# Two changes of phase in an eight-core layer kernel: who stores composed weights, when the next phase's rows are loaded, and in which pieces a composition factor is gathered

## The chip, the cores and the metric

The kernel runs on all eight cores of one Trainium2 chip. Each core computes one element of the batch, with no exchange between cores. The metric is the device time in microseconds of the slowest core. A core has TensorE (PE, the matmuls), VectorE (DVE), ScalarE (ACT), GpSimd (POOL), SyncE (SP, which only issues transfers here) and 16 DMA engines that all queues share.

## The reference, cut to what matters

For every row of x (4096 rows of 1024 numbers per core):

```python
h   = layernorm(x)                                     # outer sandwich
x0  = h; hh = layernorm(h)
v, o, gates = hh@Wv, sigmoid(hh@Wo), hh@Wf, hh@Wi      # gated running sum over the sequence
xb  = x0 + o * attn(v, gates)
m   = leaky(layernorm(xb)@W1 + b1)**2                  # 1024 -> 3072
y   = xb + m@W2 + b2                                   # 3072 -> 1024
x1  = x + layernorm(y)
# second layer, its two weights composed from 32 of 256 low-rank experts of rank 64:
W1c = sum_k w_k * A1[k] @ B1[k]                        # 1024 x 4096
W2c = sum_k w_k * A2[k] @ B2[k]                        # 4096 x 1024
out = x1 + layernorm(gelu(layernorm(x1)@W1c) @ W2c)
```

## The kernel before, in words

The kernel is written with one instruction list for each engine and semaphores between them; the order on each engine and each queue is fixed by hand. It has four stages.

**Stage 1** is a loop over 32 tiles of 128 rows (`for k in range(NT)`): projections for v and o (line 541), the gated running sum, and xb stored to a scratch in DRAM. In between TensorE composes W1c: `compose(j)`, 64 units of 16 matmuls (line 616), of which 47 are in the loop and 17 after it. A unit multiplies the first factor (`resw`) with gathered blocks of the second (`blk`, two buffers, one megabyte for each of four gathers). ScalarE copies each finished unit out of PSUM to a 128x512 buffer `wst` (`evac`, line 1106), and SP stores it to the scratch `w1c_scr` (`store_pair`, lines 269 to 272).

**The change to stage 2** starts when the loop ends. Eight pieces of W1 (128x3072, 1536 KB each) are loaded by SP into two buffers `w1st` (lines 338, 339, 349). ScalarE scales each into `w1a_b` (line 1172) and evacuates two composed units after each; VectorE accumulates each into `accw` (lines 997, 1000), from which a bias is made (`hib`, `lob`, lines 1004 and 1008; matmuls at lines 725, 726). In the same passes the first rows of the next phase are loaded (`load_xa`, line 280), normalized (line 1154) and transposed by a DMA (`cols_of_h2`, line 287). POOL loads W2 in six pieces (lines 493, 497), the last four when all 64 units are composed. SP then waits for the last store of a composed pair, loads the row `b2bc` (line 359) and the residual rows `xr` and `xo` (lines 293, 298); POOL adds `b2bc` to the first two `xr` (`add_b2`, line 460) and only then goes on to the reciprocal roots of the next rows (lines 423, 425).

**Stage 2** is a loop over 8 groups of 512 rows: `up` (line 700, 24 units), then `down` for four tiles (line 715), with residual and two normalizations for each tile (`residual`, `stream`, `norm_y`, `norm_x1`).

**The change to stage 3** lies in the last group. When the last `up` is done, POOL gathers the factor B2 in 16 pieces of 128x1024 (`gather_b2`, line 450, four buffers) and the first two blocks of A2 (`gather_a2`, line 454, four gathers for each), between its work for the last tiles. ScalarE scales the 16 pieces into `resw2` (line 1212), four after the norms of each tile.

**Stage 3** composes W2c in 64 units of 16 matmuls (line 744) into four PSUM banks; ScalarE evacuates them (line 1219), and in its own order this stands behind the two norms of the last tile. Unit j reuses a bank after unit j-4 is evacuated:

```python
if j >= 4:
    e.wait_ge(s_ce2, j - 3)
```

SP loads W1c back (line 389) once everything of stage 2 is stored. **Stage 4** is the second layer itself (lines 760 and 771), TensorE without gaps.

Of the kernel before, what the change touches and what calls it, by code (L numbers as in the profile page):

```python
# [6 lines left out]
F32 = mybir.dt.float32  # L7
# [12 lines left out]
NG = 8  # L20
# [29 lines left out]
def build_program():  # L50
# [20 lines left out]
    b2t_d = din("b2t", [NEXP * 16, 4 * D])  # L71
# [75 lines left out]
    wst = [arena(f"wst{p}", 512, BF16, 196 + p) for p in range(4)]  # L147
# [27 lines left out]
    stg2 = [arena(f"stgb{p}", D, F32, 136 + 4 * p) for p in range(4)]  # L175
# [78 lines left out]
    with nc.Block() as block:  # L254
        @block.sync
        def _(e):
# [11 lines left out]
            def store_pair(p):  # L268
                e.wait_ge(s_cev, 2 * p + 2)
                o = 2 * (p % 2)  # L270
                e.dma_start(w1c_d[:, 2 * p * 512:(2 * p + 1) * 512], wst[o]).then_inc(s_cst2[p % 2], 16)
                e.dma_start(w1c_d[:, (2 * p + 1) * 512:(2 * p + 2) * 512], wst[o + 1]).then_inc(s_cst2[p % 2], 16)

# [51 lines left out]
            done = 0  # L325
            for k in range(NT):
# [4 lines left out]
                while 2 * done + 2 <= COMP0[k + 1]:  # L331
                    store_pair(done)
                    done += 1
# [20 lines left out]
            while done < 32:  # L354
                store_pair(done)
                done += 1
# [30 lines left out]
            e.wait_ge(s_r2, 16)  # L387
# [25 lines left out]
        def _(e):  # L413
# [33 lines left out]
            def gather_b2(q):  # L447
                if q >= 4:
                    e.wait_ge(s_r2, q - 3)
                e.indirect_dma_start(stg2[q % 4], None, b2t_d, bass.IndirectOffsetOnAxis(idxu[:, 1:2], 0),  # L450
                                     element_offset=q * 1024).then_inc(s_stg2[q % 4], 16)
# [33 lines left out]
            h2 = 0  # L485
            for j in range(48, 56):
                gather_after(j)
                if j % 2 == 1:
                    rstd1(mv2[h2 % 2], s_var2, h2 + 1, s_rs2)
                    h2 += 1  # L490
# [8 lines left out]
            e.wait_ge(s_b2, 16)  # L499
            for u in range(2):  # L500
                add_b2(u)
            for g in range(NG):
# [4 lines left out]
                for i in range(4):  # L507
                    u = 4 * (g + 1) + i
                    if u < NT:
                        rstd1(mv2[u % 2], s_var2, u + 1, s_rs2)  # L510
                if g == NG - 1:
                    e.wait_ge(s_f1, 24 * NG)
                for i in range(4):
                    u = 4 * g + i
                    if g == NG - 1:
                        for q in range(4 * i, 4 * i + 4):
                            gather_b2(q)
# [5 lines left out]
                    if g == NG - 1:  # L523
                        gather_a2(0, i)
# [12 lines left out]
        def _(e):  # L537
# [198 lines left out]
            e.wait_ge(s_r2, 16)  # L736
            for j in range(64):
                n, fb, h = j // 8, j // 2, j % 2
# [4 lines left out]
                for q in range(16):  # L743
                    mm = e.matmul(fcb[j % 4], blk2[n % 2][:, q * 512 + (fb % 4) * 128:q * 512 + (fb % 4 + 1) * 128],  # L744
                                  resw2[:, q * 1024 + h * 512:q * 1024 + (h + 1) * 512],
# [316 lines left out]
        def _(a):  # L1062
# [117 lines left out]
            while j < 64:  # L1180
                evac(j)
                j += 1
            a.wait_ge(s_b1p, 1)
            for g in range(NG):
# [19 lines left out]
                for i in range(4):  # L1204
# [4 lines left out]
                    if g == NG - 1:  # L1209
                        for q in range(4 * i, 4 * i + 4):  # L1210
# [89 lines left out]
```

## Time and profile before

| | |
|---|---|
| median of 3 runs | 2541.54 us (2537.09, 2541.54, 2684.61) |
| profiled execution | 2536.47 us, span of its slowest core 2534.9 us |
| spans of the 8 cores | 2518.4 to 2534.9 us |
| TensorE busy | 2321.9 us, 92% of the span |
| DVE, ACT, POOL busy | 36%, 31%, 15% |
| DMA | 265.35 MB, mean 105 GB/s |

The slowest core is core 5, and rows without a core's name are of it. In the page's slices TensorE is full almost everywhere but at three places: the start, the tenth to twelfth slice (about 600 to 735 us) and the twenty-second and twenty-third (about 1390 to 1415 us). In the last two the DMA engines are full. In the rows "idle" in square brackets is how long the engine had been idle before the instruction, and who ended it.

### The profile page before, as it was taken

What the parts mean: (1) busy time and instruction counts of PE and PEld (TensorE: products, weight loads), DVE (VectorE), ACT (ScalarE), POOL (GpSimd) and SP (SyncE); (2) the same over time, 40 slices, a digit from 0 to 9 for tenths busy, and PEclk for the clock granted to TensorE, in tenths of its full rate; (3) what the DMA queues carried; (4) which work ended last, traced back from release to release, by engine and by line L of the source; (5) the groups of instructions that cost most, each with busy time, mean ns of one, the idle gap of its engine ahead of it and who ended that gap; (6) DMA issues with size and microseconds to landing.
All of it is one profiled execution on the core that took longest, in us unless ns stands there. A gap on an engine that the chain in (4) does not pass through costs nothing.

```text
span 2534.9 us, 30832 instructions; the slowest of 8 cores (2518.4 to 2534.9 us)
## 1 busy us (share of the span) xinstructions
PE 2321.9 (92%) x10828; PEld 1049.6 (41%) x10828; DVE 910.7 (36%) x1552; ACT 774.0 (31%) x1043; POOL 376.5 (15%) x460
## 2 busy tenths in 40 slices
PE   1658999998679999999998699999999999999998
PEld 1223444443234444444443244444444444444443
DVE  4555666654445666556764100001011010100101
ACT  3353333322443345334533211221221312222130
POOL 1230121101112223322223211000000000000000
PEclk9778999999889999999999799999999999999999
DMA  7485554537974434543335943301111121111101
GB/s 180 115 205 123 131 125 123 117 86 181 256 154 137 127 110 127 139 132 109 105 117 157 263 95 67 83 17 67 34 50 51 34 75 26 67 34 50 40 28 50
DMA packets 173481, 265.35 MB, mean 105 GB/s; under 512 B 108433, under 2 KB 116625, under 8 KB 171281
## 3 DMA queue, kind: packets, MB, share of 16 engines
q1 hardware_dynamic: 156338, 206.74, 28.0%
q0 software_dynamic: 16992, 56.63, 12.1%
q8 instruction: 90, 1.47, 0.2%
q14 instruction: 61, 0.50, 0.1%
HBM read 210.90 MB, written 67.11 MB: 110 GB/s over the span
## 4 chain that ended last, share of the span: by engine, by line
PE 84%; DMA 7%; DVE 2%; issue 2%; SPq 1%; ACT 1%; POOL 1%; DVEq 0%; ACTq 0%; POOLq 0%
PE psC L760 9%; PE psB L771 9%; PE psA L771 9%; PE psD L616 7%; PE psA L715 6%; PE psC L700 6%; PE psB L715 6%; PE psC L744 4%; PE psE L760 4%; PE psD L760 4%; PE psA L541 4%; PE psB L541 4%; PE psE L700 3%; PE psD L700 3%; PE psE L744 2%; PE psD L744 2%
## 5 line engine op out<-in xcount | busy, mean ns | idle before, releaser
L780 DVE BATCH_NORM_STATS2 st<-psA 128x6 f32<-128x512 f32 x16 | 11.2, 699 | 792.4 <-PE psA L771 792.4
L760 PE MATMUL psC<-xnT,w1c_b 128*128 128x512 bf16 x1024 | 231.5, 379 | 1.2 <-ACT w2c_b L1219 1.2
L771 PE MATMUL psA<-w2c_b,gT 128*128 128x512 bf16 x1024 | 223.6, 379 | 0.0
L771 PE MATMUL psB<-w2c_b,gT 128*128 128x512 bf16 x1024 | 223.6, 379 | 0.0
L616 PE MATMUL psD<-blk,resw 128*128 128x512 bf16 x848 | 207.3, 401 | 12.9 <-ACT wst L1106 12.9
L423 POOL TENSOR_TENSOR mva<-mva,powc 128x1 f32<-128x1 f32 x64 | 48.3, 755 | 1082.5 <-DVE mva L797 1082.5
L700 PE MATMUL psC<-h2T,w1a_b 128*128 128x512 bf16 x768 | 175.2, 381 | 0.0
L715 PE MATMUL psB<-w2a_b,mT 128*128 128x512 bf16 x768 | 168.4, 379 | 0.0
L715 PE MATMUL psA<-w2a_b,mT 128*128 128x512 bf16 x768 | 168.4, 379 | 0.0
L1038 DVE SCALAR_TENSOR_TENSOR prel<-prel 128x512 f32<-128x512 f32 x192 | 132.1, 707 | 79.2 <-ACT prel L1198 79.2
L760 PEld LDWEIGHTS psC<-xnT,w1c_b 128*128 128x128 bf16 x1024 | 100.1, 98 | 122.2 <-issue 1.6
L771 PEld LDWEIGHTS psB<-w2c_b,gT 128*128 128x128 bf16 x1024 | 100.3, 98 | 120.7
L771 PEld LDWEIGHTS psA<-w2c_b,gT 128*128 128x128 bf16 x1024 | 100.1, 98 | 120.9
L744 PE MATMUL psC<-resw,blkb 128*128 128x512 bf16 x512 | 115.6, 385 | 28.9 <-DMA blkb<-a2t,idxu 28.9
L1236 ACT ACTIVATE gT<-psC 128x512 bf16<-128x512 f32 x128 | 76.3, 597 | 211.6 <-PE psC L760 211.6
L616 PEld LDWEIGHTS psD<-blk,resw 128*128 128x128 bf16 x848 | 86.9, 103 | 124.1 <-issue 35.2
L541 PE MATMUL psA<-wv_b,hT 128*128 128x512 bf16 x512 | 126.6, 404 | 0.0
L760 PE MATMUL psD<-xnT,w1c_b 128*128 128x512 bf16 x512 | 120.9, 379 | 0.0
L760 PE MATMUL psE<-xnT,w1c_b 128*128 128x512 bf16 x512 | 120.9, 379 | 0.0
L541 PE MATMUL psB<-wo_b,hT 128*128 128x512 bf16 x512 | 117.6, 384 | 0.0
L700 PEld LDWEIGHTS psC<-h2T,w1a_b 128*128 128x128 bf16 x768 | 75.5, 98 | 91.7 <-issue 3.7
L715 PEld LDWEIGHTS psB<-w2a_b,mT 128*128 128x128 bf16 x768 | 75.2, 98 | 90.6
(182 smaller groups left out, 2811.8 us busy)
## 6 DMA issues: line engine op xcount, KB each, us to landing
xs<-x SPq DMA_DIRECT2D x32, 512.0 KB, 4.0
xb_scr<-xs SPq DMA_DIRECT2D x32, 512.0 KB, 3.9
xa<-xb_scr SPq DMA_DIRECT2D x32, 512.0 KB, 4.2
xr<-xb_scr SPq DMA_DIRECT2D x32, 512.0 KB, 3.6
xo<-x SPq DMA_DIRECT2D x32, 512.0 KB, 4.4
x_scr<-x SPq DMA_DIRECT2D x32, 512.0 KB
x1r<-x_scr SPq DMA_DIRECT2D x32, 512.0 KB, 4.1
out<-fo SPq DMA_DIRECT2D x32, 512.0 KB, 2.9
```

The lines of the kernel that those rows point to most:

```text
L423: e.tensor_tensor(m[:, 3:4], m[:, 2:3], powc[:, 0:1], op=ALU.pow).then_inc(*po.up())
L541: mm = e.matmul(ps[:, n * 512:(n + 1) * 512], hT[t % 6][:, c * 128:(c + 1) * 128], w[:, c * 1024 + n * 512:c * 1024 + (n + 1) * 512], star ...
L616: mm = e.matmul(cbank(j), resw[:, q * 1024 + i * 128:q * 1024 + (i + 1) * 128], blk[n % 2][:, q * 512:(q + 1) * 512], start=(q == 0), stop ...
L700: mm = e.matmul(fcb[j % 4], w1a_b[:, c * HA + fb * 128:c * HA + (fb + 1) * 128], h2T[g % 2][:, c * 512:(c + 1) * 512], start=(c == 0), sto ...
L715: mm = e.matmul(psAB[u % 2][:, n * 512:(n + 1) * 512], mT[:, fb * 512 + i * 128:fb * 512 + (i + 1) * 128], w2a_b[:, fb * 1024 + n * 512:fb ...
L744: mm = e.matmul(fcb[j % 4], blk2[n % 2][:, q * 512 + (fb % 4) * 128:q * 512 + (fb % 4 + 1) * 128], resw2[:, q * 1024 + h * 512:q * 1024 + ...
L760: mm = e.matmul(fcb[j % 4], w1c_b[:, o:o + 128], xnT[g % 2][:, c * 512:(c + 1) * 512], start=(c == 0), stop=(c == 7))
L771: mm = e.matmul(psAB[u % 2][:, n * 512:(n + 1) * 512], gT[:, fb * 512 + i * 128:fb * 512 + (i + 1) * 128], w2c_b[:, fb * 1024 + n * 512:fb ...
L780: v.bn_stats(st[p][:, 0:6], src[:, 0:512]).then_inc(*dv.up())
L1038: v.scalar_tensor_tensor(pr, pr, 0.01, pr, op0=ALU.mult, op1=ALU.max).then_inc(s_lk, 1)
L1236: a.activation(gT[:, fb * 512:(fb + 1) * 512], fcb[i % 4], AF.Gelu_apprx_tanh).then_inc(s_ge, 1)
```

## The change

Three things are changed.

1. ScalarE issues the stores of composed pairs: one 128x1024 buffer and one transfer for each pair in place of two 128x512. `store_pair(p - 1)` comes after the evacuation of unit 2p.
2. The first three `load_xa` are issued in step 29 of the loop instead of after the loop; the load of `b2bc` comes after those of `xr` and `xo`; POOL adds `b2bc` after the four reciprocal roots of the next group; two of these roots' waits move behind the gathers.
3. B2 is gathered in 8 pieces of 128x2048, laid out so that pieces 0 to 3 are the left half of the output columns and pieces 4 to 7 the right half. The first four and the first block of A2 are issued at once. Units of stage 3 do four left halves, then four right halves, of each block of A2. The wait for all 16 pieces becomes one for 4 before unit 0 and one for 8 before unit 4. The second block of A2 is gathered only after all 8 pieces are scaled, since its buffer lies over the pieces' buffers.

```diff
@@ SP
             for k in range(NT):
...
-                while 2 * done + 2 <= COMP0[k + 1]:
-                    store_pair(done)
-                    done += 1
+                if k == 29:
+                    for u in range(3):
+                        load_xa(u)
...
-            for u in range(3):
-                load_xa(u)
...
             for c in range(2, 8):
-                store_pair(done)
-                done += 1
...
-            for p in range(2):
-                e.wait_ge(s_cst2[p], 32 * 16)
-            e.dma_start(b2bc, b2a_d.partition_broadcast(128)).then_inc(s_b2, 16)
             e.wait_ge(s_w1s, 8)
             e.wait_ge(s_w1a, 8)
             for u in range(2):
                 load_xr(u)
                 load_xo(u)
+            for p in range(2):
+                e.wait_ge(s_cst2[p], 16 * 16)
+            e.dma_start(b2bc, b2a_d.partition_broadcast(128)).then_inc(s_b2, 16)
...
-            e.wait_ge(s_r2, 16)
+            e.wait_ge(s_r2, 8)
@@ POOL
-            e.wait_ge(s_b2, 16)
-            for u in range(2):
-                add_b2(u)
             for g in range(NG):
...
+                if g == 0:
+                    e.wait_ge(s_b2, 16)
+                    for u in range(2):
+                        add_b2(u)
                 if g == NG - 1:
                     e.wait_ge(s_f1, 24 * NG)
+                    for q in range(4):
+                        gather_b2(q)
+                    for i in range(4):
+                        gather_a2(0, i)
                 for i in range(4):
                     u = 4 * g + i
-                    if g == NG - 1:
-                        for q in range(4 * i, 4 * i + 4):
-                            gather_b2(q)
+                    if g == NG - 1 and i in (1, 2):
+                        gather_b2(2 * i + 2)
+                        gather_b2(2 * i + 3)
...
-                    if g == NG - 1:
-                        gather_a2(0, i)
+            e.wait_ge(s_r2, 8)
             for i in range(4):
                 gather_a2(1, i)
@@ PE
-            e.wait_ge(s_r2, 16)
             for j in range(64):
-                n, fb, h = j // 8, j // 2, j % 2
+                n, fb, h = j // 8, 4 * (j // 8) + j % 4, (j % 8) // 4
+                if j in (0, 4):
+                    e.wait_ge(s_r2, j + 4)
@@ ACT
+            def store_pair(p):
+                a.wait_ge(s_cev, 2 * p + 2)
+                a.dma_start(w1c_d[:, p * 1024:(p + 1) * 1024], wst[p % 2]).then_inc(s_cst2[p % 2], 16)
+
             def evac(j):
                 a.wait_ge(s_cmm, j + 1)
-                p = j // 2
-                if p >= 2 and j % 2 == 0:
-                    a.wait_ge(s_cst2[p % 2], 32 * (p // 2))
-                a.activation(wst[j % 4], cbank(j), AF.Copy).then_inc(s_cev, 1)
+                p, h = j // 2, j % 2
+                if p >= 2 and h == 0:
+                    a.wait_ge(s_cst2[p % 2], 16 * (p // 2))
+                a.activation(wst[p % 2][:, h * 512:(h + 1) * 512], cbank(j), AF.Copy).then_inc(s_cev, 1)
+                if p >= 1 and h == 0:
+                    store_pair(p - 1)
...
-                        for q in range(4 * i, 4 * i + 4):
+                        for q in ((0, 1, 2, 3), (4, 5), (6, 7), ())[i]:
                             a.wait_ge(s_stg2[q % 4], 16 * (q // 4 + 1))
-                            a.activation(resw2[:, q * 1024:(q + 1) * 1024], stg2[q % 4], AF.Copy,
+                            a.activation(resw2[:, q * 2048:(q + 1) * 2048], stg2[q % 4], AF.Copy,
                                          scale=sw[:, 1:2]).then_inc(s_r2, 1)
```

## Rows read from the trace of the kernel before

**Rows 1.** What TensorE waited for: total us, times, longest us.
```profile
PE psC L744 <- DMA blkb<-a2t,idxu: 28.9, 1, 28.9
PE psE L700 <- ACT prel L1198: 13.7, 1, 13.7
PE psD L616 <- ACT wst L1106: 12.9, 3, 11.4
PE psA L616 <- ACT wst L1106: 10.6, 2, 8.5
```

**Rows 2.** Window: us and busy (instructions) by engine, granted clock, DMA share, GB/s.
```profile
604.50:700.40 95.90, 66.41 (x319) 28.83 (x320) 38.26 (x27) 36.39 (x29) 16.32 (x18) 0.86 0.98 249
```

**Rows 3.** Timeline of TensorE: start, us, instruction, count, idle before.
```profile
604.49 3.61 PE L616 MATMUL psD<-blk,resw 128*128 128x512 bf16 x16 [0.89 <-ACT wst L1106]
734.90 3.31 PE L700 MATMUL psE<-h2T,w1a_b 128*128 128x512 bf16 x8 [13.72 <-ACT prel L1198]
758.77 10.52 PE L715 MATMUL psA<-w2a_b,mT 128*128 128x512 bf16 x48
```

**Rows 4.** Timeline of ScalarE at the first change of phase.
```profile
636.05 0.60 ACT L1106 ACTIVATE wst<-psD 128x512 bf16<-128x512 f32 x1 [16.21 <-DMA w1c_scr<-wst]
641.66 2.86 ACT L1172 ACTIVATE w1a_b<-w1st,cst_sb 128x3072 bf16<-128x3072 f32 x1 [5.01 <-DMA w1st<-w1a]
690.34 2.85 ACT L1172 ACTIVATE w1a_b<-w1st,cst_sb 128x3072 bf16<-128x3072 f32 x1 [3.15 <-DMA w1st<-w1a]
732.94 1.24 ACT L1154 ACTIVATE h2row<-xa,mva 128x1024 bf16<-128x1024 f32 x1 [17.75 <-POOL mva L425]
```

**Rows 5.** Timelines of SP and POOL there.
```profile
607.04 3.31 SPq L280 DMA_DIRECT2D xa<-xb_scr  x3
...
668.35 0.92 SPq L271 DMA_DIRECT2D w1c_scr<-wst  x1
669.32 1.64 SPq L272 DMA_DIRECT2D w1c_scr<-wst  x1
...
673.30 12.53 SPq L287 DMA_TRANSPOSE h2T<-h2row  x1
...
692.81 4.40 POOL L497 DMA_DIRECT2D w2a_b<-w2a  x4 [29.95 <-PE psA L616]
...
729.51 2.34 POOL L460 TENSOR_TENSOR xr<-xr,b2bc 128x1024 f32<-128x1024 f32 x1 [4.17 <-DMA xr<-xb_scr]
```

**Rows 6.** The tile wst, 590 to 720 us: its stores, issue to landing.
```profile
DMA to landing us min/median/max: 1.8/9.6/22.0
```

**Rows 7.** Timeline of TensorE on core 1.
```profile
727.56 2.56 PE L700 MATMUL psE<-h2T,w1a_b 128*128 128x512 bf16 x8 [3.15 <-ACT prel L1198]
...
751.69 10.52 PE L715 MATMUL psA<-w2a_b,mT 128*128 128x512 bf16 x48
```

**Rows 8.** Windows as in group 2, around and inside stage 3.
```profile
1345.00:1360.00 15.00, 15.00 (x71) 6.79 (x70) 4.26 (x7) 1.21 (x2) 4.99 (x6) 1.00 0.45 141
1500.00:1600.00 100.00, 100.00 (x465) 45.34 (x464) 0.00 (x0) 17.32 (x29) 15.02 (x16) 1.00 0.46 85
```

**Rows 9.** Timeline of TensorE at the second change of phase.
```profile
1415.47 9.53 PE L744 MATMUL psC<-resw,blkb 128*128 128x512 bf16 x32 [28.94 <-DMA blkb<-a2t,idxu]
```

**Rows 10.** Timeline of ScalarE there.
```profile
1367.23 4.25 ACT L1212 ACTIVATE resw<-stgb,sw 128x1024 bf16<-128x1024 f32 x4
...
1414.05 1.22 ACT L1159 ACTIVATE yb<-yb,mvb 128x1024 f32<-128x1024 f32 x1
...
1421.64 0.60 ACT L1219 ACTIVATE w2c_b<-psC 128x512 bf16<-128x512 f32 x1 [0.36 <-PE psC L744]
```

**Rows 11.** Timeline of POOL there.
```profile
1381.29 2.36 POOL L460 TENSOR_TENSOR xr<-xr,b2bc 128x1024 f32<-128x1024 f32 x1
...
1405.03 0.94 POOL L454 DMA_INDIRECT blkb<-a2t,idxu  x1 [0.27 <-issue]
...
1410.83 0.59 POOL L423 TENSOR_TENSOR mvb<-mvb,powc 128x1 f32<-128x1 f32 x1
```

More of the change, by code:

```diff
@@ L70, in build_program @@
     a1t_d = din("a1t", [NEXP * 16, 4 * D])
-    b2t_d = din("b2t", [NEXP * 16, 4 * D])
+    b2t_d = din("b2t", [2 * NEXP * 16, 2048])
     b1t_d = din("b1t", [8 * NEXP * 16, 2048])
@@ L146, in build_program @@
     osc = arena("osc", 128, F32, 83.25)
-    wst = [arena(f"wst{p}", 512, BF16, 196 + p) for p in range(4)]
+    wst = [arena(f"wst{p}", 1024, BF16, 196 + 2 * p) for p in range(2)]
     hT3 = [t.rearrange("p (c t) -> p c t", c=8) for t in hT]
@@ L174, in build_program @@
     blk2 = [arena(f"blkb{p}", 8192, BF16, (32, 120)[p]) for p in range(2)]
-    stg2 = [arena(f"stgb{p}", D, F32, 136 + 4 * p) for p in range(4)]
+    stg2 = [arena(f"stgb{p}", 2048, F32, 120 + 8 * p) for p in range(4)]
     w2c_b = arena("w2c_b", 32 * D, BF16, 48)
@@ L266, in cols_of_h @@
                 e.dma_start_transpose(hT3[t % 6], hrow[t % 3]).then_inc(s_hT[t % 6], 16)
[L268 to L272, printed above, removed]
             def load_xa(u):
@@ L324, in _ @@
             load_x(7)
-            done = 0
             for k in range(NT):
@@ L353, in _ @@
             e.wait_ge(s_xst[4], 16 * 4)
-            while done < 32:
-                store_pair(done)
-                done += 1
-            for p in range(2):
-                e.wait_ge(s_cst2[p], 32 * 16)
-            e.dma_start(b2bc, b2a_d.partition_broadcast(128)).then_inc(s_b2, 16)
             e.wait_ge(s_w1s, 8)
@@ L449, in gather_b2 @@
                     e.wait_ge(s_r2, q - 3)
+                h, i = q // 4, q % 4
                 e.indirect_dma_start(stg2[q % 4], None, b2t_d, bass.IndirectOffsetOnAxis(idxu[:, 1:2], 0),
-                                     element_offset=q * 1024).then_inc(s_stg2[q % 4], 16)
+                                     element_offset=(h * 4096 + i) * 2048).then_inc(s_stg2[q % 4], 16)
             def gather_a2(n, i):
@@ L484, in _ @@
                 gather_after(j)
-            h2 = 0
-            for j in range(48, 56):
+            for j in range(max(NLOOP, 48), 52):
                 gather_after(j)
-                if j % 2 == 1:
-                    rstd1(mv2[h2 % 2], s_var2, h2 + 1, s_rs2)
-                    h2 += 1
+            for u in range(4):
+                rstd1(mv2[u % 2], s_var2, u + 1, s_rs2)
             e.wait_ge(s_cmm, 56)
@@ L744, in _ @@
                     mm = e.matmul(fcb[j % 4], blk2[n % 2][:, q * 512 + (fb % 4) * 128:q * 512 + (fb % 4 + 1) * 128],
-                                  resw2[:, q * 1024 + h * 512:q * 1024 + (h + 1) * 512],
+                                  resw2[:, h * 8192 + q * 512:h * 8192 + (q + 1) * 512],
                                   start=(q == 0), stop=(q == 15))
@@ L1182, in _ @@
                 j += 1
+            store_pair(31)
             a.wait_ge(s_b1p, 1)
@@ L1216, in _ @@
             for j in range(64):
-                fb, h = j // 2, j % 2
+                fb, h = 4 * (j // 8) + j % 4, (j % 8) // 4
                 a.wait_ge(s_cm2, j + 1)
@@ L1272, in by_chunk @@
     def by_chunk(t):
-        return np.ascontiguousarray(t.reshape(NEXP * 16, 4, 8, 512).transpose(2, 0, 1, 3).reshape(8 * NEXP * 16, 2048))
+        n = t.shape[-1] // 512
+        return np.ascontiguousarray(t.reshape(NEXP * 16, 4, n, 512).transpose(2, 0, 1, 3).reshape(n * NEXP * 16, 2048))
     return {
@@ L1284, in _host_common @@
         "a1t": np.ascontiguousarray(g("L0_ffn_fc1_A").transpose(0, 2, 1).reshape(NEXP * 16, 4 * D)),
-        "b2t": g("L0_ffn_fc2_B").reshape(NEXP * 16, 4 * D),
+        "b2t": by_chunk(g("L0_ffn_fc2_B")),
         "b1t": by_chunk(g("L0_ffn_fc1_B")),
```

## The prediction

> **What bounds the kernel now.** I read the busy shares first: TensorE is busy 92% of the span, so only its gaps can be won. The list of what it waited for puts the gaps that this change can reach at 28.9 + 13.7 + 12.9 + 10.6 = 66.1 us [rows 1]. The windows then show where they lie: in the first change of phase TensorE works 66.4 of 95.9 us and the DMA engines are 98% busy [rows 2]. So the first place is bound by transfers at 249 GB/s, not by an order alone, while the second place is one idle stretch of 28.9 us before unit 0 of stage 3 [rows 9].
>
> **First place, what is taken out.** (a) The stall of 13.72 us in `up(0)` [rows 3] is ScalarE waiting 17.75 us for the roots of row tile 4 [rows 4]. POOL owed them but stood at `add_b2`, whose second addition began at 729.51 [rows 5], behind `b2bc`, behind the last store of a pair. With the additions moved behind the roots this wait is gone, and so is the slow restart: eight matmuls took 3.31 us, against 8 x 0.219 = 1.75 us by the row of 48 in 10.52 [rows 3]. Gain on core 5: 13.7 + 1.5 = 15.2 us, and `down(0)` starts at 743.6. But the time is the slowest core's. Core 1 lost only 3.15 us and about 0.8 of restart there, and starts `down(0)` at 751.69, so without the stall at 747.7 [rows 7]. The slowest core so gains 758.8 - 747.7 = 11 us. The additions themselves, 2 x 2.34 us [rows 5], then lie beside `up` and are due only when the first `down` ends, 10 us after 743.
>
> (b) The last piece of W1 is scaled at 690.34 [rows 4]; bias and `up(0)` hang on it. Three loads of 512 KB [rows 5] leave the saturated stretch: 1.57 MB at 249 GB/s is 6.3 us. In the loop, with DMA half idle, I cost them at nothing; were that cover gone, the same 6.3 us. SP also no longer issues stores ahead of the seventh piece (0.92 + 1.64 = 2.6 us for the pair ahead of it [rows 5]). Against it: ScalarE's waits for landed stores (16.21 us before 636.05 [rows 4] is the longest) held back the last units. The last one needs only the evacuations of the seventh pass, so without them I put it some 15 us earlier, so POOL issues the four last loads of W2 (692.81 now [rows 5]) while the last W1 piece and the transposes still travel. I take 4 us back. Net 6.3 + 2.6 - 4 = 5 us. The bounds: nothing (the waits give only compose time, which W1 hides) and 10 us. The 23.5 us of compose stalls [rows 1] are otherwise no gain: evacuations follow the W1 pieces in ScalarE's order. First place together: 11 + 5 = 16 us, between 8 and 26.
>
> ScalarE pays one issue for each pair. SP spent up to 1.64 us on one [rows 5]; ScalarE is 38% busy in that stretch [rows 2], so that is hidden, and in the loop too. What is late next is the landing: evacuation of 2p waits for store p-2, which now leaves one unit later. A pass over one W1 piece takes (690.34 - 641.66)/5 = 9.7 us [rows 4], and stores took 9.6 us in the median and 22.0 at most [rows 6], standing behind 1.5 MB pieces in SP's queue. On another queue I expect them under 9.7.
>
> What the row shows is 9.6 us of landing behind a long queue [rows 6]. The Trainium skill, in "DMA: Bandwidth & Descriptors", section "Queues, rings and completion order", has a DMA engine alternate between its queues by packets, but lets a transfer complete only after that engine's earlier writes in all queues; by it the stores would not get below what is in flight. Were they to stay at, say, 12 us, each of six passes would be 2.3 us longer and the sum 14 us smaller. No row here shows two such queues together.
>
> **Second place.** The last `down` ends at 1415.47 - 28.94 = 1386.5 [rows 9], and the last `up` four times 10.36 us [rows 3] earlier, at 1345. Four old pieces of 512 KB took 0.45 x 15 = 6.8 us of all DMA engines [rows 8], so a new one of 1 MB takes 3.4. A gather of A2 takes 0.46 x 100 / 16 = 2.9 [rows 8]. Four of each are 25 us from 1348, and some 5 for the rows of the last tiles: landed by 1380, under the `down` of the last tiles. ScalarE scales a new piece in about 1.96 us (4.25 / 4 = 1.06 for 1024 columns [rows 10], 2.86 for 3072 [rows 4], so 0.90 for each further 1024): four from 1367.2 [rows 10] end at 1375. Unit 0 so starts at 1386.5 and the wait of 28.9 us is gone, with 9.53 - 32 x 0.215 = 2.6 us of slow restart [rows 8, 9].
>
> **But most of the gap comes back at unit 4.** It needs pieces 4 to 7, and it needs bank 0 evacuated. Pieces 6 and 7 are issued after POOL's addition for row tile 31, which ends at 1383.7 [rows 11], so by 1386. They land about 9 us later (the 1 MB gather of 1405.03 fed unit 0 at 1415.47, 10.4 [rows 9, 11]). ScalarE has them scaled by 1398. POOL then issues four gathers, 1.2 us each, to 1403, and only then the last tile's roots. From that root (1410.83 [rows 11]) to the end of the first evacuation (1421.64 + 0.60 [rows 10]) it took 11.4 us, of which ScalarE spent 2.0 on late pieces (it began `norm_y` at 1414.05, two after the root was ready). 9.4 us remain: norm, addition, statistics, root, norm, evacuation. Bank 0 is free at 1412.4. TensorE has done units 0 to 3 by 1386.5 + 4 x 3.45 = 1400.3 (16 x 0.215 for a unit [rows 8]) and waits 12 us, with 1.5 us of slow restart. Before, this chain was hidden under units 0 to 3. Bounds: 8 us if the pieces land at once; 17 if each step behind them is 1 us later and pieces land after 13. The second A2 block, issued by 1403, is due at 1427, 24 us for 12 of DMA work: nothing. The third block, issued at 1428 beside 8 MB of W1c loads, is due at 1455.5; 1 us for that (0 to 4). Gain: 28.9 + 2.6 - 12 - 1.5 - 1 = 17 us, between 10 and 22.
>
> **Sum.** 16 + 17 = 33 us from the profiled 2536.5 (span 2534.9 and 1.6 around it): 2503.5. The median of the runs stands 5 us above the profiled execution; I take 2505.
>
> **Rivals.**
> - Nothing is given back at unit 4: 31.5 us there, 2536.5 - 16 - 31.5 = 2489. For it: the change waits only for 8 pieces. Against it: the order of ScalarE, by which the evacuation stands behind two norms. Chance 0.08. A first place that gives its 26 and a second that gives 22 also end here, at 2488.5: 0.08.
> - The first place stays bound by transfers: the W2 loads admitted earlier push the last W1 piece and the transposes (12.53 us of issue already [rows 5]) back, and only 4 us are left: 2536.5 - 4 - 17 = 2515.5. The 98% share speaks for it. Chance 0.2.
> - Slower: stores on ScalarE's queue land late. If they take 22.0 us [rows 6], each of six passes over W1 lasts 22 in place of 9.7: 74 us more, against 33 won, 2577.5. It decides from 9.7 + 33/6 = 15 us of landing. The median of 9.6 speaks against it. Chance 0.04, a third of it over 2%.
> - The change doesn't do what it says, the first eight gathers land after 1386.5 and unit 0 still waits 20 us: the chain to bank 0 goes on meanwhile, so little is lost, 2508. Chance 0.05.
> - My forecast: 0.55, own range 2494 to 2516.
>
> **Numbers.** 80% range 2486 to 2522: from the both-full case to the transfer-bound one with its own spread. 2% is 51 us, about what a measurement here can tell from no change; below 2490.7 lie the first rival's cases, 0.16, and over 2592 0.02.
>
> **What would show it.** (1) No wait at line 700 for ScalarE, POOL's line 460 after the roots. (2) Last scaling of W1 5 us earlier relative to the first tail unit; if not, (b) is wrong. (3) Unit 0 at line 744 right behind line 715. (4) A wait of about 12 us at line 744 released by line 1219, not by a gather. (5) Landing of wst stores under 10 us and no idle time of ScalarE on them. A wait of TensorE on A2 after unit 8, or scaling of pieces held by DMA past 1400, would break the sum.

## The result and the profile after

The changed kernel takes 2526.3 us in the median of its runs (lowest 2522.8), the kernel before 2542.4 us on the same chips. The ratio is 0.9937 with a 95% interval of 0.9925 to 0.9950: 16 us faster, 0.6%. The medians have all runs in them; the ratio leaves out those in which the cores of a die show a lower granted clock, up to 17% longer. The prediction was 2505 us, a gain of 33 to 37 us, with a range of 2486 to 2522. It was wrong on the size: half of the gain did not come.

The profiled execution has spans of 2503.6 to 2521.5 us; its slowest core is core 7, and rows without a core's name are of it. The spread of the cores is mostly a spread of when their stage 1 ends (597 to 612 us here, 595 to 611 before), and this moved by 0.5 us in the mean. So the comparison goes by stretches of each core, with the median of the eight cores for each. Their bounds are rows of TensorE's timeline: the first composed unit behind the loop (the 0.89 us row that [rows 3] begin with), the first `down`, the end of the last `down`, the first matmul of stage 4.

| stretch, median of 8 cores, us | before | after | difference |
|---|---|---|---|
| start to first unit behind the loop (mean) | 604.1 | 603.6 | -0.5 |
| from there to the first `down` | 147.8 | 138.8 | -9.0 |
| first `down` to the end of the last | 627.7 | 629.6 | +1.9 |
| from there to stage 4 | 254.1 | 245.1 | -9.0 |
| stage 4 to the end | 894.7 | 895.4 | +0.7 |

These sum to -15.9 us, which is the measured 16. The forecast had 16 and 17 us in the second and fourth line.

What TensorE of the changed kernel waited for (total us, times, longest us), to be held against [rows 1]:

```profile
PE psC L734 <- ACT w2c_b L1216: 19.9, 1, 19.9
...
PE psB L714 <- DVE lob L998: 14.9, 1, 14.9
PE psA L605 <- ACT wst L1100: 10.0, 2, 7.2
...
PE psC L689 <- DMA h2T<-h2row: 5.1, 1, 5.1
...
PE psC L734 <- DMA blkb<-a2t,idxu: 1.4, 1, 1.4
```

The 28.9 us on the gather are gone, and so are the 13.7 us in `up(0)`. In their place stand 19.9 us on ScalarE's evacuation, where 12 were expected, and a wait of 5.1 us that no list of before has: the first `up` on the transposed rows. The wait for the bias (`lob`) is 14.9 us, where it was 6.9: TensorE is done with the composed units sooner. The first change of phase in the view by windows (us, busy time and instructions of PE, PEld, DVE, ACT, POOL, then granted clock, DMA share, GB/s), beside [rows 2]:

```profile
612.10:707.70 95.60, 63.39 (x321) 27.92 (x322) 38.63 (x28) 36.21 (x29) 15.39 (x18) 0.88 1.05 254
```

From the first unit to the start of `up` it is as long as before, 95.6 against 95.9 us (95.7 against 93.8 in the median of the cores), with the DMA engines as full. What the stretch to the first `down` gained, it gained inside `up(0)`. TensorE's timeline there (start, us, instruction, count, idle before):

```profile
701.11 0.16 PE L714 MATMUL psB<-ocb,hib 128*128 128x1 bf16 x1 [14.89 <-DVE lob L998]
...
707.67 5.39 PE L689 MATMUL psC<-h2T,w1a_b 128*128 128x512 bf16 x16 [5.14 <-DMA h2T<-h2row]
...
750.89 2.32 PE L704 MATMUL psA<-w2a_b,mT 128*128 128x512 bf16 x10
753.75 0.59 PE L704 MATMUL psA<-w2a_b,mT 128*128 128x512 bf16 x2 [0.54 <-DVE mT L1033]
755.07 8.18 PE L704 MATMUL psA<-w2a_b,mT 128*128 128x512 bf16 x36 [0.73 <-ACT mT L1200]
```

`up(0)` runs from 707.67 to 750.89 without a stall, 43.2 us against 58.3 on the slowest core of before. The last two rows show a small new cost: with no stall ahead of it, the first `down` comes before `mT` is whole. These 1.3 us are most of the 1.9 us by which stage 2 is longer. ScalarE and its queue (ACTq), and SP, in the same place:

```profile
633.65 0.60 ACT L1100 ACTIVATE wst<-psD 128x512 bf16<-128x512 f32 x1 [6.23 <-DMA w1c_scr<-wst]
...
647.99 0.60 ACT L1100 ACTIVATE wst<-psA 128x512 bf16<-128x512 f32 x1 [10.22 <-DMA w1c_scr<-wst]
648.06 0.33 ACTq L1093 DMA_DIRECT2D w1c_scr<-wst  x1
...
692.00 2.85 ACT L1168 ACTIVATE w1a_b<-w1st,cst_sb 128x3072 bf16<-128x3072 f32 x1 [9.54 <-DMA w1st<-w1a]
```

```profile
669.77 1.23 SPq L338 DMA_DIRECT2D w1st<-w1a  x1
...
675.72 9.87 SPq L281 DMA_TRANSPOSE h2T<-h2row  x1
```

```profile
686.76 2.97 POOL L482 DMA_DIRECT2D w2a_b<-w2a  x4 [24.93 <-PE psA L605]
...
747.94 5.11 POOL L447 TENSOR_TENSOR xr<-xr,b2bc 128x1024 f32<-128x1024 f32 x2
```

ScalarE still stands before evacuations until a store has landed (29.2 us in all, median of the cores, against 23.3 before). The last piece of W1 is issued at 669.77 and scaled only from 692.00, 22.2 us later. In the median of the eight cores it is 24.5 us from issue to scaling, and was 19.6 before. POOL adds `b2bc` last, behind the roots, as meant.

The second change of phase. First TensorE, then POOL, then ScalarE:

```profile
1380.31 7.07 PE L734 MATMUL psC<-resw,blkb 128*128 128x512 bf16 x32
...
1390.67 3.62 PE L734 MATMUL psE<-resw,blkb 128*128 128x512 bf16 x16
1414.21 8.85 PE L734 MATMUL psC<-resw,blkb 128*128 128x512 bf16 x32 [19.93 <-ACT w2c_b L1216]
```

```profile
1382.50 2.36 POOL L447 TENSOR_TENSOR xr<-xr,b2bc 128x1024 f32<-128x1024 f32 x1 [3.86 <-DMA xr<-xb_scr]
1385.03 1.03 POOL L437 DMA_INDIRECT stgb<-b2t,idxu  x1 [0.16 <-issue]
...
1404.25 0.94 POOL L441 DMA_INDIRECT blkb<-a2t,idxu  x1 [0.27 <-issue]
1405.21 0.59 POOL L409 TENSOR_TENSOR mvb<-mvb,powc 128x1 f32<-128x1 f32 x1
```

```profile
1395.57 3.88 ACT L1209 ACTIVATE resw<-stgb,sw 128x2048 bf16<-128x2048 f32 x2
1406.33 1.24 ACT L1155 ACTIVATE yb<-yb,mvb 128x1024 f32<-128x1024 f32 x1 [6.88 <-POOL mvb L411]
1412.34 1.24 ACT L1162 ACTIVATE xnrow<-x,mvc 128x1024 bf16<-128x1024 f32 x1 [4.78 <-POOL mvc L411]
1413.49 1.06 ACT L1216 ACTIVATE w2c_b<-psC 128x512 bf16<-128x512 f32 x2
```

Unit 0 starts right behind the last `down`, without a wait. Unit 4 waits until bank 0 is evacuated, and that follows the last tile's two norms. The chain is the forecast one, only later: pieces 6 and 7 are issued from 1385.0, 4.7 us after the last `down` ended (1380.3), where I had them 0.5 us before it.

### The profile page after: what moved, and what is told of

It reads as the page before. It is cut to its first block, busy times and chain, and to the rows that moved or that the text cites. A ratio compares the mean times of both kernels' runs of the same rounds, so it can differ in the third digit from the quotient of the medians.

```text
span 2521.5 us, 30770 instructions; the slowest of 8 cores (2503.6 to 2521.5 us)
## 1 busy us (share of the span) xinstructions
PE 2314.8 (92%) x10828; PEld 1046.5 (42%) x10828; DVE 914.9 (36%) x1552; ACT 771.9 (31%) x1035; POOL 367.8 (15%) x452
## 3 DMA queue, kind: packets, MB, share of 16 engines
q0 software_dynamic: 15840, 56.63, 11.9%
## 4 chain that ended last, share of the span: by engine, by line
PE 83%; DMA 9%; issue 3%; DVE 2%; ACT 1%; POOL 1%; another core or an unknown queue 0%; SPq 0%; DVEq 0%; ACTq 0%; POOLq 0%
PE psC L750 9%; PE psB L761 9%; PE psA L761 9%; PE psD L605 6%; PE psC L689 6%; PE psB L704 6%; PE psA L704 6%; PE psE L750 4%; PE psD L750 4%; PE psA L530 4%; PE psB L530 4%; PE psC L734 4%; PE psD L689 3%; PE psE L689 3%; DMA w1c_scr<-wst 2%
## 5 line engine op out<-in xcount | busy, mean ns | idle before, releaser
L734 PE MATMUL psC<-resw,blkb 128*128 128x512 bf16 x512 | 114.9, 383 | 21.3 <-ACT w2c_b L1216 19.9
L704 PEld LDWEIGHTS psA<-w2a_b,mT 128*128 128x128 bf16 x768 | 74.9, 98 | 92.7 <-issue 2.7
```

The lines of the kernel that those rows point to most:

```text
L704: mm = e.matmul(psAB[u % 2][:, n * 512:(n + 1) * 512], mT[:, fb * 512 + i * 128:fb * 512 + (i + 1) * 128], w2a_b[:, fb * 1024 + n * 512:fb ...
```

## The experiments

Ratios are to the kernel before, by runs on the same chip, with the 95% interval. "To the first `down`" and "last `down` to stage 4" are the stretches of the table (147.8 and 254.1 before, 138.8 and 245.1 after). The diffs are cut to the lines that matter: the signal at the end of a transfer (`.then_inc`) and what follows from an edit elsewhere are left out.

**The three parts, each alone, on the kernel before.** The stores by ScalarE:

```diff
+            def store_pair(p):
+                a.wait_ge(s_cev, 2 * p + 2)
+                a.dma_start(w1c_d[:, p * 1024:(p + 1) * 1024], wst[p % 2])
```

> The kernel before with the first part alone: ScalarE stores whole pairs. What the changed kernel's trace shows so far: its waits for stores moved from one of 16.2 us to six of 3 to 10 us. Theory A (stores are nearly neutral): the compose stalls of 23.5 us shrink but end under the W1 loads, the stall of 13.7 us at line 700 stays, as the last pair's store still stands ahead of b2bc; 2535 to 2543 us, within 5 us of before. Rival B (the late landings on the second queue hold ScalarE and so the W1 passes): 5 to 15 us slower than before. Rival C (SP freed of stores is worth my 2.6 us and more): 3 to 8 us faster.

Ratio 0.9998 (0.9973 to 1.0023), 145.5 us to the first `down`. Its waits on TensorE, slowest core:

```profile
PE psC L729 <- DMA blkb<-a2t,idxu: 30.0, 1, 30.0
PE psB L710 <- DVE lob L993: 16.4, 1, 16.4
...
PE psC L685 <- DMA h2T<-h2row: 5.0, 1, 5.0
PE psE L685 <- ACT prel L1190: 1.6, 1, 1.6
```

It looks neutral, but what it gains and costs is hidden. The last W1 piece is scaled 83.5 us after the first unit, as before (83.4), while the composed units end 9.7 us sooner; so TensorE waits 16.4 us for `lob` in place of 6.9, and nothing is won there. Then come the 5.0 us on `h2T` that are in the changed kernel too: `up(0)` starts 98.5 us after the first unit, against 93.8. The stall in `up(0)` is down to 1.6 us here (0.6 to 6.9 us on the eight cores, 1.8 to 13.7 before) mostly because `up(0)` starts later; POOL's additions end only 2.0 us sooner.

The order of loads and additions (part 2):

```diff
+                if k == 29:
+                    for u in range(3):
+                        load_xa(u)
...
+                if g == 0:
+                    e.wait_ge(s_b2, 16)
+                    for u in range(2):
+                        add_b2(u)
```

> The kernel before with the second part alone: rows loaded in step 29, b2bc and its additions later. Theory A (this part carries the gain of the first place): the wait at line 700 for ScalarE is gone and the stretch from the first tail unit to the first down is 9 us shorter, 2530 to 2536 us, 6 to 12 us faster. Rival B (stall and loads only shift the wait to the transposes or to SP's stores): under 3 us faster.

Ratio 0.9936 (0.9918 to 0.9953), 130.8 us to the first `down`: 17 us from this part alone, more than either theory had, and as much as the whole change is worth. `up(0)` starts 7.1 us sooner after the first unit and takes 11.3 us less (medians).

```profile
PE psC L744 <- DMA blkb<-a2t,idxu: 29.8, 1, 29.8
...
PE psB L725 <- DVE lob L1008: 6.6, 1, 6.6
```

There is no wait on `prel` of line 700's `psE` and none on `h2T`, and `lob` costs 6.6 us.

B2 in column halves (part 3):

```diff
-            e.wait_ge(s_r2, 16)
+                if j in (0, 4):
+                    e.wait_ge(s_r2, j + 4)
```

> The kernel before with the third part alone: B2 in column halves. Theory A: the wait before unit 0 (28.9 us) is gone, one of 19 to 20 us before unit 4 takes its place, the stretch from the last down to stage 4 is 245 in place of 254 us, 7 to 10 us faster (2532 to 2536). Rival B (the parts do not add, as the DMA state left by the first change matters): outside 5 to 12 us faster.

Ratio 0.9964 (0.9948 to 0.9980): 9 us. The last `down` to stage 4 takes 244.3 us, as in the changed kernel.

```profile
PE psC L749 <- ACT w2c_b L1224: 19.3, 1, 19.3
PE psE L704 <- ACT prel L1203: 12.3, 1, 12.3
```

The 19 us at unit 4 belong to this part alone; the stall in `up(0)` is untouched.

**Parts 2 and 3 without the stores.** The changed kernel with the two 128x512 stores of a pair back on SP:

```diff
-                a.dma_start(w1c_d[:, p * 1024:(p + 1) * 1024], wst[p % 2])
+                e.dma_start(w1c_d[:, 2 * p * 512:(2 * p + 1) * 512], wst[o])
+                e.dma_start(w1c_d[:, (2 * p + 1) * 512:(2 * p + 2) * 512], wst[o + 1])
```

> The changed kernel with the stores back on SP in halves, all else as changed. Parts two and three together. If the parts add except for the stores: first down at 131 us after the first tail unit, 245 us from the last down to stage 4, ratio to the kernel before 0.9936 x 0.9964 = 0.990, 2512 to 2517, 8 to 12 us faster than the changed kernel. Rival: the stores' part is not what costs, the second and third part disturb each other: no faster than 2522.

Ratio 0.9898 (0.9872 to 0.9923). 0.9936 x 0.9964 is 0.9900, so parts 2 and 3 simply add, and the changed kernel's 0.9937 is 10 us worse than that. The stretch to the first `down` is 131.4 us, 7.4 less than in the changed kernel. SP's and ScalarE's rows for the last piece of W1:

```profile
671.37 2.07 SPq L350 DMA_DIRECT2D w1st<-w1a  x1
```

```profile
690.74 2.86 ACT L1177 ACTIVATE w1a_b<-w1st,cst_sb 128x3072 bf16<-128x3072 f32 x1 [3.14 <-DMA w1st<-w1a]
```

19.4 us from issue to scaling, against 22.2 above (medians 19.6 and 24.5). So the part that was costed at nearly nothing eats 5 to 10 us of the others' gain (5 by two kernels further below, whose stretch to the first `down` has the changed kernel's code and took 136.8 and 137.9 us).

**Why the stores cost.** Two ways were open: ScalarE's waits for landed stores hold its passes over W1, or the composed units end earlier and let the four last loads of W2 out earlier. First, three buffers for pairs instead of two:

```diff
-                if p >= 2 and h == 0:
-                    a.wait_ge(s_cst2[p % 2], 16 * (p // 2))
+                if p >= 3 and h == 0:
+                    a.wait_ge(s_cst2[p % 3], 16 * (p // 3))
```

> The changed kernel with three pair buffers in place of two, so that evacuation 2p waits for the store of pair p-3. In the changed kernel ScalarE waits 30.2 us in six waits for stores, and W1 pieces 3 to 6 are scaled right after such a wait. Theory A (these waits set the W1 passes): the waits vanish, the last W1 piece is scaled 4 to 10 us earlier after the first tail unit, and the time falls by 3 to 8 us against the changed kernel, to 2518 to 2523. Rival B (the DMA engines are full anyway): ScalarE's waits go over to W1 pieces, the last piece lands where it did, 2525 to 2528.

Ratio 0.9909 (0.9891 to 0.9927), 134.1 us to the first `down`. ScalarE's waits on stores went from 29.2 us to none. The last piece of W1 was issued 2.4 us earlier after the first unit (53.9 against 56.3 us) and scaled 0.7 us earlier (78.8 against 79.5). That is no difference: the two kernels with the same code up to there scaled it at 78.7 and 82.6. So the waits are not seen to set the passes: the transfer takes up what they free. What was won is in the transposes. The last of the four before `up(0)` was issued 4.7 us earlier (57.7 against 62.4) and landed 90.3 us after the first unit, against 95.5 (92.6 and 94.4 in those two). TensorE's wait for it is gone on six of the cores; but it is gone on five and on three cores in those two as well, so 2.7 to 4.7 us is all that can be said of the gain in this stretch.

Then the four last loads of W2 held until the last piece of W1 is scaled:

```diff
             e.wait_ge(s_cmm, 64)
+            e.wait_ge(s_w1s, 8)
```

> The changed kernel, but POOL waits for the eighth W1 piece to be scaled before it issues the last four loads of W2. Medians over the cores so far, from the first tail unit: with stores on SP and rows early (the second part alone) the W2 loads go out at 80.0 us, behind the last W1 piece (76.4), and the first down starts at 130.8; in the changed kernel they go out at 73.8, ahead of it (79.5), and the transposes hold TensorE 5 to 8 us more, first down at 138.8. Theory A (the W2 loads, let out early by the faster stores, push the last W1 piece and the transposes back): the wait for transposes vanishes, the last piece is scaled at 76 to 77, first down at 130 to 132, 5 to 9 us faster than the changed kernel. Theory B (ScalarE's own waits for late stores set the W1 passes): the last piece stays at 79 to 80 and the transposes late, under 2 us faster.

Ratio 0.9913 (0.9893 to 0.9933), 134.5 us. TensorE on the slowest core:

```profile
695.63 0.16 PE L715 MATMUL psB<-ocb,hib 128*128 128x1 bf16 x1 [15.70 <-DVE lob L999]
...
697.30 6.02 PE L690 MATMUL psC<-h2T,w1a_b 128*128 128x512 bf16 x15 [0.24 <-issue]
```

The wait for `h2T` is gone on all cores, and the last transpose lands 80.9 us after the first unit in place of 95.5, so it was the early W2 loads that held the transposes. But the last piece of W1 was scaled 80.1 us after the first unit, no earlier than 79.5: the W2 loads did not cause that. This leaves its longer way from issue to scaling, and for it the stores were put in all four combinations of queue and form. One 128x1024 store for a pair on SP:

```diff
-                a.dma_start(w1c_d[:, p * 1024:(p + 1) * 1024], wst[p % 2])
+                e.dma_start(w1c_d[:, p * 1024:(p + 1) * 1024], wst[p % 2])
```

> The changed kernel with SP issuing the stores, but as one 128x1024 transfer for a pair, as ScalarE does it there. It tells the queue from the form of the store. Theory A (a third queue with traffic takes its share of the DMA engines from the last W1 piece): last W1 piece 19 to 20 us from issue to scaling, as with two stores on SP, against 23 to 25 with ScalarE's queue; first tail unit to first down 131 to 132 and a ratio of 0.990. Theory B (the form matters: one transfer of twice the size, or one that leaves later): 23 to 25 us as in the changed kernel, 135 to 139 to the first down.

Two 128x512 stores on ScalarE's queue:

```diff
-                a.dma_start(w1c_d[:, p * 1024:(p + 1) * 1024], wst[p % 2])
+                a.dma_start(w1c_d[:, 2 * p * 512:(2 * p + 1) * 512], wst[p % 2][:, :512])
+                a.dma_start(w1c_d[:, (2 * p + 1) * 512:(2 * p + 2) * 512], wst[p % 2][:, 512:])
```

> The changed kernel with ScalarE issuing two 128x512 stores for a pair instead of one 128x1024. With e9 it completes the square of queue and form. Theory A (the queue): last W1 piece still 23 to 25 us from issue to scaling and the first down 138 us after the first tail unit, ratio 0.994. Theory B (the form): 19 to 20 us, and 132 to 135 us. Either way ScalarE issues 32 more transfers; if those are exposed, the ratio is above 0.995.

| stores | last W1 piece, issue to scaling, us | to the first `down` | ratio |
|---|---|---|---|
| SP, two of 128x512 | 19.6 | 131.4 | 0.9898 (0.9872 to 0.9923) |
| SP, one of 128x1024 | 20.8 | 131.6 | 0.9917 (0.9896 to 0.9937) |
| ScalarE, one (the change) | 24.5 | 138.8 | 0.9937 (0.9925 to 0.9950) |
| ScalarE, two | 22.9 | 136.6 | 0.9934 (0.9916 to 0.9952) |

The times are medians of the eight cores. The queue decides; one store instead of two adds 1.2 to 1.6 us on either. Over all fourteen profiled kernels, before and after among them, the median is 19.5 to 20.8 us in the seven with the stores on SP and 22.9 to 24.9 us in the seven with them on ScalarE. The larger part, 3.3 to 3.7 us, is the queue's. With two stores on ScalarE the transposes did not wait, but ScalarE waited 35.5 us for stores and the composed units ended 8.5 us later than in the change: the cost moved, and the ratio stayed.

The traces also show what each queue moved from issue to scaling of that piece (queue, packets, MB, share of the 16 engines' time). The changed kernel, 669.77 to 692.00 us:

```profile
q0 software_dynamic: 1055, 2.10, 60.5%
q1 hardware_dynamic: 1434, 2.55, 37.7%
q10 hardware_dynamic: 377, 0.67, 8.9%
```

Parts 2 and 3 with two stores on SP, 671.37 to 690.74 us:

```profile
q0 software_dynamic: 915, 1.81, 56.0%
q1 hardware_dynamic: 2673, 2.94, 52.1%
```

Here q0 goes with what POOL issues, q1 with what SP issues, and q10 is there only where ScalarE stores. In the median of the cores all queues together move 237 GB/s in the changed kernel and 243 in the other, POOL's 92 and 93, ScalarE's 30 and none, and SP's 113 and 150. Over the seven kernels of each kind SP's queue has 109 to 122 GB/s with ScalarE's stores beside it and 145 to 151 with the stores in it, where those of the last units stand behind the piece. So the load in SP's queue loses to a third queue with traffic, as theory A of the kernel with one store on SP has it. The step from there to the time is smaller than the 4.9 us: the piece is also issued 1.8 us sooner, and ends 1.9 us later.

**Why the wait at unit 4 is longer.** On the slowest core POOL's addition for the last tile began 3.9 us late because `xr` had not landed (6.2 to 7.2 us on six others). SP had issued this load in time:

```profile
1365.87 0.51 SPq L287 DMA_DIRECT2D xr<-xb_scr  x1
```

It landed 16.5 us later, beside the eight gathers (16.5 to 19.8 us on seven cores). In the kernel before, the same load took 3.5 to 5.2 us on the four cores that record it, and no addition waited. The addition was moved behind the root of the row tile before:

```diff
+                        if u == NT - 2:
+                            add_b2(NT - 1)
                         rstd1(mv4[u % 2], s_var4, u + 1, s_rs4)
-                        if u + 2 < NT:
+                        if u + 2 < NT - 1:
```

> The changed kernel, but POOL adds b2bc to the rows of tile 31 only after the root for tile 30's residual, so that a late load of these rows (16.5 us to landing behind the gathers, 5.5 before) no longer holds the gathers of pieces 6 and 7 and the norms. Theory A (this load is why 19.9 us are waited before unit 4 and not 12): the wait falls by 3 to 6 us to 14 to 17, 245.5 becomes 240 to 243. Rival B (the pieces themselves land late behind the first eight gathers): the wait stays at 19 to 20, and ScalarE waits for pieces.

Ratio 0.9919 (0.9890 to 0.9948); the last `down` to stage 4 took 244 us, as after, and unit 4 still waited 13 to 21 us (19.1 in the median). Theory A fell: the late addition is not the one thing that holds the chain. ScalarE on the slowest core shows what else is late:

```profile
1372.86 1.24 ACT L1164 ACTIVATE xnrow<-x,mvc 128x1024 bf16<-128x1024 f32 x1 [4.78 <-POOL mvc L411]
1377.71 2.00 ACT L1211 ACTIVATE resw<-stgb,sw 128x2048 bf16<-128x2048 f32 x1 [3.61 <-DMA stgb<-b2t,idxu]
1383.19 2.00 ACT L1211 ACTIVATE resw<-stgb,sw 128x2048 bf16<-128x2048 f32 x1 [3.48 <-DMA stgb<-b2t,idxu]
1385.10 1.23 ACT L1157 ACTIVATE yb<-yb,mvb 128x1024 f32<-128x1024 f32 x1
```

Pieces 4 and 5 come 3.6 and 3.5 us after ScalarE is free for them, and `norm_y` of tile 30, with all that follows, stands behind them in its order. In the changed kernel six of the eight cores show the same (0.7 to 7.2 us before piece 4 and 1.8 to 3.6 before piece 5), but not the slowest, core 7, nor core 6. There both stand side by side: `norm_y` of tile 30 waits for POOL's root, behind the late addition, on five cores (4.1 us on core 7), and follows right on piece 5 on the other three.

The order of the evacuations by itself:

```diff
+            for j in range(4):
+                evac2(j)
             norm_y(NT - 1)
             norm_x1(NT - 1)
-            for j in range(64):
+            for j in range(4, 64):
```

> The changed kernel, but ScalarE evacuates units 0 to 3 of stage 3 ahead of the last tile's two norms. Theory A (the wait of 19.9 us before unit 4 is the chain of these norms): it shrinks to what the eighth piece of B2 sets, 5 to 7 us, on an evacuation or on the piece; but the second A2 block, issued only when the eighth piece is scaled, is then needed 14 us after, so a wait of 3 to 7 us for a gather appears before unit 8. From the last down to stage 4: 234 to 240 in place of 245.5; 5 to 11 us faster than the changed kernel, 2515 to 2521. Rival B (the pieces of B2 are what is late): the wait stays above 15 us.

Ratio 0.9880 (0.9852 to 0.9907). The last `down` to stage 4 took 235.3 us, 9.8 less than after. TensorE, core 2:

```profile
1380.30 3.62 PE L734 MATMUL psE<-resw,blkb 128*128 128x512 bf16 x16
1391.04 8.62 PE L734 MATMUL psC<-resw,blkb 128*128 128x512 bf16 x32 [7.12 <-ACT w2c_b L1214]
...
1410.72 4.65 PE L734 MATMUL psC<-resw,blkb 128*128 128x512 bf16 x13 [4.16 <-DMA blkb<-a2t,idxu]
```

What remains at unit 4 are 5 to 7 us, an evacuation that stands behind the scaling of pieces 6 and 7, and the next gather of A2 begins to show at unit 8 (the last row is cut at 1415 us). This edit and the stores on SP together:

> The changed kernel with the stores of composed pairs back on SP and with ScalarE evacuating units 0 to 3 of stage 3 ahead of the last tile's norms. Both edits gained alone: 0.9937 to 0.9898 and 0.9937 to 0.988 of the kernel before. Theory A (the two places lie 500 us apart and share nothing): the gains multiply, 0.9898 x 0.988 / 0.9937 = 0.984, about 2499 us; first tail unit to first down 131.5, last down to stage 4 235. Theory B (the second place depends on when the first one ends, or the slowest core is set by another thing by now, the time at which its first tail unit starts): the stretches shrink alike but the time stays over 0.986.

Ratio 0.9864 (0.9846 to 0.9881), 2505.3 us, the fastest kernel of the study and the time that the prediction gave for the change. 130.7 us to the first `down` and 232.3 from the last to stage 4: each stretch shrank as it did alone. But the ratio is what theory B has (over 0.986), not theory A's product of 0.984, which is just outside the interval. The two stretches together are 20.9 us below the changed kernel, which would make 0.9855, and that the interval holds; so nothing shows that the places disturb each other, and the product asked for more than the stretches gave.

Last, the four gathers of the first A2 block issued behind pieces 4 and 5, in that kernel:

```diff
-                    for i in range(4):
-                        gather_a2(0, i)
...
+                        if i == 1:
+                            for c in range(4):
+                                gather_a2(0, c)
```

> As e7, with the four gathers of the first A2 block issued behind pieces 4 and 5 of B2 instead of ahead of them. Theory A (pieces 4 and 5 are late because they stand behind 8 MB of gathers in POOL's queue): ScalarE no longer waits for them (3 to 7 us before), the norms of tile 30 come that much earlier, the wait before unit 4 (5 to 7 us with the evacuations in front) falls to under 3, and unit 0 waits at most 2 us for A2 because 4 MB of it are landed by 1386. Theory B (they are late by the rows' loads and the issue on POOL, or A2 is then late itself): pieces 4 and 5 land as before, or unit 0 waits over 4 us for the block; stretch from last down to stage 4 unchanged at 235 or longer.

Ratio 0.9909 (0.9891 to 0.9927): 10 to 11 us slower than without it. ScalarE, then TensorE, slowest core (the TensorE row is cut at 1385 us):

```profile
1368.88 1.24 ACT L1172 ACTIVATE xnrow<-x,mvc 128x1024 bf16<-128x1024 f32 x1 [4.78 <-POOL mvc L426]
1370.03 3.88 ACT L1218 ACTIVATE resw<-stgb,sw 128x2048 bf16<-128x2048 f32 x2
```

```profile
1381.92 3.57 PE L750 MATMUL psC<-resw,blkb 128*128 128x512 bf16 x8 [11.50 <-DMA blkb<-a2t,idxu]
```

Theory A was right on the cause: pieces 4 and 5 are scaled without a wait on all eight cores, so they were late because of the four gathers ahead of them. The rows of the last tile land 3.7 to 5.5 us after their issue again (six cores record it), and no addition waits: these gathers were behind both delays. It was wrong on the price: the block is then itself late, and unit 0 waits 6.7 to 11.9 us for it. The megabytes that unit 0 and unit 4 need do not fit ahead of both; the order of the change is the better one.

## Why the prediction was wrong, point by point

**(a) The stall in `up(0)`: right.** It is gone in every kernel that has part 2 (0.4 us are left on one core of one of them), and stayed at 12.3 us on the slowest core of the one that has only part 3. The 11 us by which the slowest core was to gain, with the 6.3 us for the rows moved to step 29, make 17.3; part 2 alone measured 17.0, 11.3 us of it inside `up(0)` and 7.1 ahead of it (medians, which need not add).

**(b) The stores' part: the term that failed first.** It stood in the sum as 2.6 us of SP's time won less 4 us given back, -1.4. Measured beside part 2 it is -7.4 (138.8 against 131.4; -5.4 and -6.5 by the two kernels with the same code up to there). The mechanism of the 4 us was right: the composed units end sooner after the first (73.2 us against 85.6 before), W2 goes out sooner, the transposes wait; holding W2 back gave 4.3 us. What the working did not have is that the last W1 piece takes 4.9 us longer (24.5 against 19.6) once the stores are one for a pair and on a queue of their own, as SP's queue then moves 113 GB/s in place of 150; it is issued 1.8 us sooner and scaled 1.9 later than with the stores on SP. The prediction took it that taking stores out of SP's queue could only help what stands in that queue. The prediction had named what would show (b) wrong, the last scaling less than 5 us earlier relative to the first unit: 79.5 against 83.4 is 3.9.

**(5) The stores' landing: half right.** The median of 7.9 to 9.3 us on the six cores that record it is under the 9.7 that was the bound, and the longest went from 22.0 [rows 6] to between 13.4 and 15.4. But ScalarE did stand on them, 29.2 us in all, since the store of a pair now leaves a unit later. In the kernel with three buffers the last scaling did not move without these waits; by the transposes, which went out 4.7 us sooner without it, it may have cost 2.7 to 4.7 us. The Trainium skill's page "DMA: Bandwidth & Descriptors" says in the section "Queues, rings and completion order" that a transfer completes only after its engine's earlier writes in all queues. By this a queue of its own brings a store no early landing, which agrees with a median that hardly moved (5.3 to 11.4 us on seven cores before); the longest landings did get shorter. The same page, in "Issuing engines are not separate DMA queues", says that transfers of all engines share the 16 DMA engines and interleave; the longer way of the last W1 piece in this case's runs agrees with it, 24.5 against 19.6 us, as do the 113 and 150 GB/s of SP's queue, and this is what should have been weighed.

**Second place, unit 0: right.** It starts right behind the last `down` on all cores, and the 28.9 us are gone.

**Second place, unit 4: the step that failed second.** Cause and releaser were as forecast, a wait for ScalarE's evacuation behind the last norms; the size was 19.3 us in the median instead of 12. From the end of scaling pieces 6 and 7 to the end of the first evacuation the working has 14.4 us; measured are 1413.49 + 0.60 less 1395.57 + 3.88, 14.6. All of the miss lies before. The working has pieces 6 and 7 scaled 11.5 us after the last `down` (1398 less 1386.5), and their landing sets that. They were scaled 19.1 us after it (1399.45 less 1380.31), and on no core did ScalarE wait for them to land: they stand behind the two norms of tile 30. These norms were late in two ways. POOL's root for them stands behind the addition for tile 31, which the working let end where [rows 11] have it, 2.8 us before the last `down` ends, and which ended 4.6 us after it, because its rows landed 16.5 us after their issue. And in ScalarE's order they stand behind pieces 4 and 5, which I did not follow at all. Both go back to the eight gathers, 8 MB in all, that are issued at once. I had costed these and the rows as "landed by 1380", that is as transfer time, and then took POOL's times from the old trace as if nothing behind the gathers came later. Moving the addition alone gave nothing, as the pieces were still late. With four of the gathers behind pieces 4 and 5 neither was late, and `norm_y` of tile 30 began 4.1 us after the last `down` in place of 7.3; but unit 0 paid for it. Taking the evacuation out of the chain gave 9.8 us.

**Third block and restart: right.** Up to 2.7 us on the gather before unit 16 (1 forecast), 8.85 us for 32 matmuls, 2.0 us of restart (1.5 forecast).

**Not in the sum:** 1.9 us at the first `down`, which waits for `mT` once `up(0)` has no stall, and 0.7 us in stage 4 that every kernel with part 3 has and whose cause stays open.

**The sum again:** 33 forecast; less 6.0 for the stores (7.4 - 1.4), less 7.3 at unit 4, less 1.9 and 0.7, is 17.1, against 16 measured. (The working cites [rows 3] for a `down` of 10.36 us, where the row has 10.52; this moves the first gathers by 0.6 us and no term.)

**The rivals.** "Bound by transfers" was the nearest for the first place: it had its mechanism (W2 admitted earlier pushes the last W1 piece and the transposes back), at 4 us left in place of the 9 measured; but the 13.7 us of the stall did come, so its 2515.5 was off too, because the second place fell short as well. The case of both places short at once had no chance of its own, and the range ended at 2522. Late stores in the sense of 15 us and more, and late first gathers, did not happen.

## What to carry to other kernels

A transfer moved to another engine's queue is not free for those left behind: where the DMA engines are full, ask which waiting load loses to it, and what its end lets out. Where an edit makes one wait vanish, follow the next consumer through every engine's order with the new order, not with times read from the old trace. And an edit that measures as neutral alone can cost its neighbour's gain: here the stores' part hid its cost under a stall that another part removes, and only the kernel with the other two parts alone showed it.

## What the runs showed of the hardware

With the DMA engines full, the queue from which the stores are issued changes how long a 1.5 MB load in SP's queue takes, by 3.3 to 3.7 us of 20. Over all cores of the fourteen kernels it takes 17.9 to 22.0 us with the stores on SP and 21.6 to 27.6 with them on ScalarE. SP's queue moves 145 to 151 GB/s in the first group and 109 to 122 in the second, of 222 to 244 in all. Freeing ScalarE of 29 us of waits moved the end of that load by 0.7 us, less than the 3.9 us between kernels with the same code. And a 512 KB load of SP's that lands in 3.5 to 5.2 us elsewhere took 16.5 to 19.8 us beside eight gathers of 1 MB.
